# Two halves of a transpose group placed between the taps of an offset convolution, and wider matmuls on constants

### What is the reference?

```python
x = _L0_conv_ref(...); x = _L1_conv_ref(...)      # mixtures of experts
x = _L2_conv_ref(...); x = _L3_conv_ref(...)      # deformable bottlenecks
# inside a deformable bottleneck
out = relu(norm(conv(x, w1)))                      # 256 -> 64 channels
om = conv(out, w_off, pad=1) + b_off               # 64 -> 27: the offset convolution
off_x, off_y, mask = om[:, :9], om[:, 9:18], sigmoid(om[:, 18:])
sampled = bilinear_sample(out, py + off_y, px + off_x) * mask[:, None]
out = relu(norm(einsum('bckhw,ock->bohw', sampled, w2)))
out = relu(norm(conv(out, w3)) + x)                # 64 -> 256 channels
```

### Which lines change?

The first eight transposes of the step after the next are no longer issued at the start of that step, but in two groups of four inside the offset convolution, ahead of taps 2 and 6. This holds for the fourteen calls of `off_conv` inside the step loop; the first two, ahead of the loop, stay as they were. The matmuls on constants have 512 columns in place of 128, and their number is a quarter, rounded up.

```diff
--- before.py
+++ after.py
@@ -744,8 +744,8 @@
             def keep_warm(b, n):
 
 
-                for _ in range(n):
-                    mm(bank[b][0:CB, 0:P], c1w[:, 0, 0, :], c1w[:, 0, :, :].rearrange("p k c -> p (k c)"), start=True, stop=True)
+                for _ in range((n + 3) // 4):
+                    mm(bank[b][0:CB, :], c1w[:, 0, 0, :], cst[:, 0:N], start=True, stop=True)
 
             def raw_conv(t):
 
@@ -905,13 +905,16 @@
             ins.then_inc(c1f_done, 1)
             keep_warm(5, 8)
 
-            def off_conv(w, b=3):
+            def off_conv(w, b=3, woven=None):
 
 
                 l, t = VISITS[w]
                 pe.wait_ge((LA, LB)[l].out1_ready, t + 1)
                 order = [4, 0, 1, 2, 3, 5, 6, 7, 8]
                 for k in order:
+                    if woven is not None and k in (2, 6):
+
+                        turn_half(woven, 0 if k == 2 else 1)
                     dy, dx = k // 3 - 1, k % 3 - 1
                     y0, y1 = max(0, -dy), min(IMG_H, IMG_H - dy)
                     x0, x1 = max(0, -dx), min(IMG_W, IMG_W - dx)
@@ -933,16 +936,19 @@
                     ins = pe.transpose(bank[2][:, S_OM + h * P:S_OM + (h + 1) * P], om_sb[:, w % 2, h], ident)
                 ins.then_inc(om_t_done, 1)
 
+            def turn_half(n, h):
+                pe.wait_ge(st_ready, 2 * n + h + 1)
+                if h == 0 and n > 0:
+                    pe.wait_ge(s_ready, n)
+                for j in range(4):
+                    c = n % 2 * 2 * SRC + h * 5 * P + j * P
+                    pe.transpose(bank[h][:, j * P:(j + 1) * P], st_flat[:, c:c + P], ident)
+
             def turn(n):
 
 
                 for h in range(2):
-                    pe.wait_ge(st_ready, 2 * n + h + 1)
-                    if h == 0 and n > 0:
-                        pe.wait_ge(s_ready, n)
-                    for j in range(4):
-                        c = n % 2 * 2 * SRC + h * 5 * P + j * P
-                        pe.transpose(bank[h][:, j * P:(j + 1) * P], st_flat[:, c:c + P], ident)
+                    turn_half(n, h)
 
             def turn_ninth(n):
 
@@ -1055,7 +1061,8 @@
                 a1, a2 = tile_of(v - 1, 0), tile_of(v - 2, 0)
                 u1, u2 = tile_of(v - 1, 1), tile_of(v - 2, 1)
                 if n + 1 < STEPS:
-                    turn(n + 1)
+                    if not (q == 2 and v + 2 < len(VISITS)):
+                        turn(n + 1)
                 else:
                     pe.wait_ge(s_ready, n + 1)
                 if q == 3 and v + 2 < len(VISITS):
@@ -1093,7 +1100,7 @@
                     conv3(LB, u1, q - 2)
                 if q == 1 and v + 2 < len(VISITS):
                     pe.wait_ge(g_ready[0], n + 2)
-                    off_conv(v + 2)
+                    off_conv(v + 2, woven=n + 2)
             l6, l7 = TILES - 2, TILES - 1
             keep_warm(4, 8)
             pe.wait_ge(LB.g_mu, TILES)
```

### What did one profiled run look like?

One profiled execution on the slowest core, in us unless ns is written; L12 is line 12 of the kernel. 1 busy time (PEld: TensorE's weight loads), 2 busy tenths in 40 slices (PEclk: granted clock), 3 DMA queues, 4 the chain that ended last, 5 costly groups with the idle time before them and its releaser, 6 DMA issues.

```text
span 534.1 us, 17891 instructions
## 1 busy us (share of the span) xinstructions
PE 490.2 (92%) x7824; PEld 364.2 (68%) x7824; DVE 346.7 (65%) x558; ACT 355.1 (66%) x661; POOL 30.2 (6%) x51
## 2 busy tenths in 40 slices
PE   3799999999989899999999999999999999989870
PEld 1289999999967666766767667667677675666550
DVE  5851003410129676777677767667979999999886
ACT  1252333533237878978787788868877888787766
POOL 0000000000000000000000000000010311303340
PEclk9999999999998999999999999999999999999995
DMA  8999996755000000000000000000000202112125
GB/s 338 414 421 417 328 407 264 269 214 226 1 2 4 4 3 1 4 3 2 2 2 3 3 2 4 2 3 2 3 4 1 82 4 80 44 41 80 40 84 194
DMA packets 12267, 53.45 MB, mean 100 GB/s; under 512 B 1176, under 2 KB 1432, under 8 KB 8096
## 3 DMA queue, kind: packets, MB, share of 16 engines
q1 hardware_dynamic: 12048, 52.19, 25.3%
q10 hardware_dynamic: 144, 0.13, 0.1%
HBM read 43.93 MB, written 8.39 MB: 98 GB/s over the span
## 4 chain that ended last, share of the span: by engine, by line
PE 61%; DVE 15%; ACT 10%; issue 7%; DMA 3%; POOL 2%; SPq 1%; ACTq 0%; DVEq 0%; POOLq 0%
PE psum L826 9%; PE psum L839 9%; PE psum L995 7%; PE psum L945 7%; PE psum L971 7%; PE psum L923 5%; PE psum L1004 4%; PE psum L766 4%; ACT g_sb L535 4%; DVE st L1291 3%; DMA x<-in_x 3%; DVE arena L1384 2%; PE psum L810 1%; PE psum L862 1%; SPq L320 1%
## 5 line engine op out<-in xcount | busy, mean ns | idle before, releaser
L995 PEld LDWEIGHTS psum<-s_src,g_sb 128*64 128x64 f32 x2560 | 79.8, 138 | 31.4 <-issue 22.6
L1291 DVE TENSOR_TENSOR st<-arena 128x576 f32<-128x576 f32 x128 | 90.7, 750 | 0.8
L995 PE MATMUL psum<-s_src,g_sb 128*64 128x64 f32 x2560 | 88.7, 224 | 0.0
L971 PE MATMUL psum<-c2w,out 64*64 64x320 f32 x1024 | 85.7, 445 | 1.5 <-DVE arena L1372 1.5
L535 ACT ACTIVATE g_sb<-psum 128x640 f32<-128x640 f32 x128 | 83.3, 708 | 1.5 <-PE psum L971 1.4
L527 ACT ACTIVATE s_src<-psum 128x1152 f32<-128x1152 f32 x64 | 72.0, 1125 | 10.0 <-PE psum L950 9.9
L945 PEld LDWEIGHTS psum<-cst,st 128*128 128x128 f32 x512 | 55.0, 141 | 26.6 <-issue 22.3
L449 ACT ACTIVATE s_src<-psum,cst 128x128 f32<-128x128 f32 x112 | 31.7, 367 | 59.4 <-PE psum L826 59.4
L945 PE MATMUL psum<-cst,st 128*128 128x128 f32 x512 | 70.3, 279 | 1.0 <-issue 0.8
L826 PE MATMUL psum<-st,arena 128*128 128x128 f32 x448 | 52.5, 276 | 0.0
L826 PEld LDWEIGHTS psum<-st,arena 128*128 128x128 f32 x448 | 52.0, 192 | 0.7 <-issue 0.2
(11 more groups left out here) (170 smaller groups left out, 628.0 us busy)
## 6 DMA issues: line engine op xcount, KB each, us to landing
arena<-in_w SPq DMA_DIRECT2D x32, 1024.0 KB, 11.8
x<-in_x SPq DMA_DIRECT2D x16, 512.0 KB, 9.9
out_y<-x SPq DMA_DIRECT2D x15, 512.0 KB, 3.1
c2w<-in_c2w SPq DMA_DIRECT2D x1, 640.0 KB
cst<-in_consts SPq DMA_DIRECT2D x1, 547.0 KB, 16.0
out_y<-x SPq DMA_DIRECT2D x2, 256.0 KB, 2.6
offw<-in_offw SPq DMA_DIRECT2D x2, 144.0 KB
c3w<-in_c3w SPq DMA_DIRECT2D x2, 128.0 KB
```

The source lines that it names most:

```text
L971: ins = mm(bank[(3, 6)[i] + h][tap * CB:(tap + 1) * CB, 0:GW], out1[r, c:c + PIX], c2w[r, l, tap, :], start=True, stop=True)
L995: ins = mm(bank[5][h * CB:(h + 1) * CB, c:c + PIX], g_sb[:, n % 2, i, h, j * CB:(j + 1) * CB], s_src[:, n % 2, chunk, i * PIX:(i + 1) * PI ...
L1291: dv.tensor_tensor(st[:, 2 * (n % 2) + h, :].rearrange("p (k a b) -> p k a b", k=TAPS, a=IMG_H), spread(hats[:, w % 4, h, q, 1], 3, full), ...
```

### How long did it take before?

| | before |
|---|---|
| median of 3 runs | 536.48 us (535.75 to 536.97) |
| the profiled execution's own time | 536.68 us |
| its span in the trace | 534.1 us |
| TensorE matmul busy (PE) | 490.2 us, 92% |
| TensorE weight load busy (PEld) | 364.2 us, 68% |
| ScalarE busy (ACT) | 355.1 us, 66% |
| VectorE busy (DVE) | 346.7 us, 65% |
| mean granted TensorE clock | 0.985 of full |
| chain that ended last: PE, DVE, ACT, issue | 61%, 15%, 10%, 7% |

### What happened to the run time?

Change in run time: +1.9%.

The changed kernel takes 546.84 us, the median of 4 runs (546.56 to 547.10), against 536.73 us before on the same chip: 10.1 us slower, a ratio of 1.0186 with a 95% interval of 1.0172 to 1.0201. The profiled execution took 546.93 us; its span is 544.3 us, 10.2 us more than before, so the trace holds the whole loss. The mean granted TensorE clock was 0.990 after and 0.985 before, so the clock does not explain it.

The account below looks back on a forecast made before the run. TensorE was taken to set the time between the two channel mixtures and the tail. The sum was 536.5 + 4 - 2.3 - 1.2 = 537.0 us, a little slower and nearly a draw, with a range of 533.0 to 539.8 us.

Parts of the forecast that it names:

- That TensorE sets the time there: Between the two channel mixtures and the tail, TensorE works back to back and sets the time; its long waits are listed.
- The price of a change of array shape, about 0.1 us each, 5.6 us for fourteen calls, of which 4 us reach the end: At each woven call, two more whole-array/tiled changes in either direction cost 0.4 us; 4 us was added to the sum.
- That no new wait would come: At the woven calls, the vector engine's products for that turn finish before the convolution starts, so no new wait; no time added.
- The 2.3 us of instruction waits at the woven calls: At the fourteen woven calls, transposes between taps give instructions more time to arrive, winning back 2.3 us.
- The 1.2 us in the first offset convolution: Fewer constant-matmul instructions ahead of the first offset convolution move its 2.10 us gap back, partly hidden; 1.2 us won.

### Why was the prediction wrong?

The change lost 10.1 us because the weaving, that is the transposes put between the taps of each offset convolution (a call), has two prices on TensorE, which sets the time in most of the loop. Putting the transposes between the taps makes TensorE change between tiled and whole-array matmuls four times more in each call, 0.67 us a call. And with no transposes left behind the convolution, `products` waits for ScalarE to copy the convolution's result out of the two PSUM banks that `products` writes next, 0.67 us in nine of fourteen visits. In a visit of the first deformable layer both show in full: the period, from one call's first tap to the next call's, rose from 21.45 to 22.78 us, by 1.33 us. Before, the eight transposes stood at the start of the next step, right behind the convolution. The range, up to 2.8 us above the sum, had no room for these prices.

**That TensorE sets the time there.** Right in the first deformable layer: vector engine and ScalarE kept their busy times (346.7 and 354.4 us after), and the 1.33 us that a call grew lengthened the visit by as much. It did not hold to the end, which the prediction had allowed for.

**The price of a change of array shape, about 0.1 us each, 5.6 us for fourteen calls, of which 4 us reach the end.** The mechanism was right, the term too small: 0.67 us for four changes, 0.17 us each, or 14 x 0.67 = 9.4 us. It was read from the matmuls at a single change, from the ninth transpose to the products; a pair, into the whole array and out again, costs 0.33 us. The weight loads of the kernel before already show 0.17 us at that same change:

```profile
327.29 0.74 PEld L971 LDWEIGHTS psum<-c2w,out 64*64 64x64 f32 x16 [0.17 <-issue]
```

With all eight transposes in one group, two changes fewer, the kernel took 542.7 us and the call 0.34 us less, with the same semaphores; with four groups of two it took 550.9 us. That tells the changes from the waits ahead of the halves. Transposes that are followed by other matmuls on the whole array, those for a mean, show no gap between their weight loads (337.22 + 0.86 to 338.05 us after the change). The Trainium skill's TensorEngine Tiling (Array Packing), under Tiling Modes, Key Properties, says that changing the tiling mode drains TensorE; the trace agrees, with a gap of 0.17 us between weight loads at each of the four changes.

**That no new wait would come.** This step failed. It looked only at the vector engine's weights for the transposes, which were indeed ready: no wait of the woven transposes for them is listed. It missed the other side: what the transposes had hidden where they stood before. ScalarE's copy takes 0.63 us and starts when the last tap is done; before, 0.92 us of transposes ran meanwhile. After, 0.88 us pass from the ninth transpose to `products` in place of 0.21, nine times: 9 x 0.67 = 6.0 us. In the other five visits matmuls for a mean stand in between and cover it in four (0.24 us before and after) and in part in one (0.43 us). With half of the transposes left behind the convolution, the wait was gone but for 0.17 us, and the kernel took 540.2 us against 542.7 us with one group of eight between the taps and as many changes of shape. With the change as it is but `sums` ahead of `products` in the nine visits, the wait was gone too and the kernel took 543.5 us, though 3.2 us of waits for ScalarE's copies of the products came up in the next step.

**The 2.3 us of instruction waits at the woven calls.** About right. The prices sum to 9.4 + 6.0 = 15.4 us, and the fourteen calls together, from first tap to `products`, grew from 50.26 to 63.28 us, by 13.0: some 2.4 us were won back in them. The gaps listed at these calls fell from 2.3 to 0.3 us, and with the wider matmuls on constants alone they were still 2.2 us, so it was the weaving that won them.

**The 1.2 us in the first offset convolution.** About right in the trace: the gap of 2.10 us went, and the third call started 1.57 us earlier. But with the wider matmuls on constants alone the kernel took 535.28 us, a ratio of 0.9994 (0.9981 to 1.0007): no measurable gain. What became of the 1.6 us that the third call was early there is open; the gaps at the fourteen calls in the loop came to 2.2 us as before, at other calls.

So 13.0 - 1.57 = 11.4 us are accounted for, against 10.2 us by which the span grew. Of the missing 1.2 us some 0.65 us went in the visit between the last two calls: the first of them grew from 3.86 to 4.50 us, and the period from one to the other stayed at 22.2 us. In all seven kernels measured it is 22.14 to 22.24 us, whether that call takes 3.74 or 4.88 us, so TensorE's calls do not set the time there. What sets it, and where the rest went, is not shown.

### What carries over to other kernels?

Before moving filler work out of a place, ask what it hid there: here eight transposes gave ScalarE the time to empty the banks that the next matmuls write, and moving them ahead of the last taps turned that copy into a wait. Keep matmuls of one array shape together, and count the changes that a new order adds, in both directions, before counting the gaps that it closes. The gaps listed at the calls that a new order touches tell roughly what it can win, and here they were 2.3 us against 15.4 us of prices.

### What did the runs show of the hardware?

The price of a change of shape was not constant: one and two groups between the taps added 0.33 and 0.67 us to a call, four groups only 1.03 us, so the third and fourth cost 0.18 us each. The gaps are not smaller there: with four groups all nine changes of a call have 0.15 to 0.17 us between weight loads, 1.47 us together, but the same weight loads took 2.47 us in place of 2.70 us before the change. Why they did is open.

In runs of 64x32 tiled matmuls at about 14 ns each, every one with a weight load, gaps of 0.15 to 2.1 us stood inside or behind some of the sixteen calls, and which calls had them changed when 52 instructions were taken out ahead of the first one. The profile names no releaser for these gaps. That TensorE waited there for its instructions fits the shift, but is not shown. The Trainium skill's Runtime: NRT & Kernel Launch, under Instruction fetch mechanics, says that instructions are refilled in blocks of 16 KiB and that the cost of crossing a boundary is mostly hidden. The profile's instruction queue agrees on the size, with 1.03 MB in 63 packets before the change; on the hiding, these calls would differ if the gaps are refills, with up to 2.10 us in one gap.
